# A two-layer transformer block: guards and attention sums leave PSUM in another way, PSUM banks are shared by all steps, and the steps are reordered

### What is the reference?

```python
# layer 0: evidence from a context, three experts, a gate
nx = layer_norm(x) * gamma + beta
evidence = softmax((nx @ Wq) @ (ctx @ Wk).T * 128**-0.5) @ (ctx @ Wv)
combined = concat([nx, evidence, anchor])
routed = sum_e(router_probs[e] * (silu(combined @ e_w1[e] + e_b1) @ e_w2[e] + e_b2))
x = x + sigmoid(silu(combined @ gate_w1 + gate_b1) @ gate_w2 + gate_b2) * (routed @ out_w + out_b)

# layer 1: self attention, cross attention (16 heads of width 8), MLP
c6 = silu(c) @ W_mod + b_mod                       # shift, scale, gate, twice
q, k, v = split(modulate(ln(x)) @ W_qkv)
x = x + gate_a * (softmax(q @ k.T * 8**-0.5) @ v @ W_proj)
q, (k, v) = ln(x) @ W_qc, split(ln(context) @ W_kvc)
x = x + softmax(q @ k.T * 8**-0.5) @ v @ W_cproj
x = x + gate_m * (gelu(modulate(ln(x)) @ W_mlp1) @ W_mlp2)
```

### Which lines change?

The guards are transposed in f32 and split into a bf16 part and a rest as they leave PSUM, on 16 partitions, in place of being split in SBUF before a bf16 transpose; the second part now lies 32 partitions further, and the selecting matrix with it. The mix is divided by its denominators as it leaves PSUM (all three thirds, 384 columns), and the thirds are added afterwards in SBUF. Every claim of a PSUM bank now chooses among all eight the one whose last reader stands earliest in the list. TensorE no longer repeats a wait that an earlier one covers. Ten matmuls of the identity by itself, read by nobody, stand at the front of TensorE's work. The lists START, ITEM, SIDE_WORK and END have a new order; of them only the beginning of START and ITEM are shown. `rows` moves into a part of another tile.

```diff
 START = [
-    ("kq_w",), ("kq", 0), ("v0", 0), ("kq", 1), ("hat", 0), ("hat_out", 0), ("s0", 0), ("hat", 1), ("begin", 0, 0),
...
+    ("stats", 0), ("warm", 6), ("stats", 1), ("warm", 4), ("kq_w_out",), ("kq_w",), ("hat_out", 0), ("v0", 0),
+    ("kq", 0), ("v0_out", 0), ("hat", 0), ("hat_out", 1), ("kq", 1), ("norm", 0), ("s0", 0), ("kq_out", 0),
...
 ITEM = [
-    ("scores", 1, 0), ("scores_out", 1, 0), ("probs1", 0, 0), ("scores_out", 1, 1), ("probs1_out", 0, 0),
-    ("scores", 1, 1), ("scores", 1, 2), ("scores_out", 1, 2), ("probs1", 0, 1), ("scores", 1, 3),
-    ("probs1_out", 0, 1), ("scores_out", 1, 3), ("probs1", 0, 2), ("probs1_out", 0, 2), ("mix", -1), ("guard", 1),
-    ("mix_out", -1), ("probs1", 0, 3), ("probs1_out", 0, 3), ("guard_t", 1), ("guard_t_out", 1)]
+    ("scores", 1, 0), ("scores", 1, 1), ("scores_out", 1, 0), ("scores", 1, 2), ("probs1", 0, 0),
+    ("probs1_out", 0, 0), ("scores_out", 1, 1), ("scores_out", 1, 2), ("scores_out", 1, 3), ("probs1", 0, 1),
+    ("probs1_out", 0, 1), ("scores", 1, 3), ("probs1", 0, 2), ("probs1_out", 0, 2), ("mix", -1), ("mix_out", -1),
+    ("probs1", 0, 3), ("probs1_out", 0, 3), ("guard_t_out", 1), ("guard_t", 1)]
...
+            passed = {}
+
+            def after(sem, n):
+
+                if n > passed.get(sem.name, 0):
+                    pe.wait_ge(sem, n)
+                    passed[sem.name] = n
...
+            def warm_(n):
+
+                after(S["ident_made"], 1)
+                for _k in range(n):
+                    pe.matmul(banks[:, 7, 0:P], ident[:, :], ident[:, :], start=True, stop=True)
...
-                bank = [0, 1, 2][(i * NC + c) % 3]
-                o = claim(("scores", i, c), "scores_read", i * NC + c + 1, [bank])
+                o = claim(("scores", i, c), "scores_read", i * NC + c + 1, ALL)
...
             def guard_t_(i):
-                pe.wait_ge(S["guard_ready"], i + 1)
-                o = claim(("guard_t", i), "guard_t_ready", i + 1, free())
-                pe.transpose(o.bitcast(BF16)[:, 0:P], guard_pair[:, i % 2, :], ident_h[:, :])\
-                    .then_inc(S["guard_t_made"], 1)
+                after(S["scores_read"], NC * (i + 1))
+                o = claim(("guard_t", i), "guard_t_ready", i + 1, ALL)
+                pe.transpose(o[:, 0:P], guard[:, i % 2, :], ident[:, :]).then_inc(S["guard_t_made"], 1)
...
-                bank = [3, 4][(i * NC + c) % 2]
-                o = claim(("probs1", i, c), "p_high", i * NC + c + 1, [bank])
+                o = claim(("probs1", i, c), "p_high", i * NC + c + 1, ALL)
...
-                o = claim(("mix", i), "mix_read", i + 1, [5])
+                o = claim(("mix", i), "mix_read", i + 1, ALL)
...
-            def guard_(i):
-                dve.wait_ge(S["scores_read"], NC * (i + 1))
...
-                link(dve.tensor_copy(guard_pair[:, i % 2, 0:NH], guard[:, i % 2, :]))
-                dve.tensor_tensor(guard_pair[:, i % 2, NH:2 * NH], guard[:, i % 2, :], guard_pair[:, i % 2, 0:NH],
-                                  ALU.subtract).then_inc(S["guard_ready"], 1)
...
-                dve.tensor_copy(guard_t[:, i % 2, :], bank(("guard_t", i)).bitcast(BF16)[:, 0:P])\
-                    .then_inc(S["guard_t_ready"], 1)
+                o = bank(("guard_t", i))[0:NH, 0:P]
+                high, low = guard_t[0:NH, i % 2, :], guard_t[2 * NH:3 * NH, i % 2, :]
+                link(dve.tensor_copy(high, o))
+                dve.tensor_tensor(low, o, high, ALU.subtract).then_inc(S["guard_t_ready"], 1)
...
-                dve.reciprocal(rden[:], o[:, :, 3 * D])
-                dve.tensor_reduce(t, o[:, :, 0:3 * D].rearrange("p h (s d) -> p h d s", s=3), AX_X, ALU.add)\
-                    .then_inc(S["mix_read"], 1)
+                link(dve.reciprocal(rden[:], o[:, :, 3 * D]))
+                scaled = thirds.rearrange("p (h x) -> p h x", h=NH)
+                dve.tensor_tensor(scaled, o[:, :, 0:3 * D], rden[:, :].unsqueeze(2).to_broadcast([P, NH, 3 * D]),
+                                  ALU.mult).then_inc(S["mix_read"], 1)
                 dve.wait_ge(S["mix_read"], i + 1)
-                dve.tensor_tensor(t, t, rden[:, :].unsqueeze(2).to_broadcast([P, NH, D]), ALU.mult)\
-                    .then_inc(S["attn_ready"], 1)
+                dve.tensor_reduce(t, scaled.rearrange("p h (s d) -> p h d s", s=3), AX_X, ALU.add)                    .then_inc(S["attn_ready"], 1)
```

More of the change, by code:

```diff
@@ L64 @@
[L64 to L73, removed]
@@ new lines @@
+    ("norm", 1), ("hat", 1), ("begin", 0, 0), ("s0_out", 0), ("begin", 0, 1), ("kq_out", 1), ("p0", 0),
+    ("s0_out", 1), ("s0", 1), ("anchor",), ("p0_t", 0), ("anchor_out",), ("stats", 2), ("v0", 1), ("stats", 3),
+    ("begin", 0, 2), ("begin", 0, 3), ("ev", 0), ("w2_t", 0), ("p0", 1), ("p0_t_out", 0), ("p0_t", 1),
+    ("v0_out", 1), ("row_cols",), ("hidden", 0, 0), ("hidden", 0, 1), ("ev_out", 0), ("row_cols_out",),
+    ("w2_t_out", 0), ("norm", 2), ("w2_out", 0), ("hidden_out", 0, 0), ("hidden_out", 0, 1), ("w2_out_out", 0),
@@ new lines @@
+    ("rows",), ("router", 0), ("norm", 3), ("hidden", 0, 2), ("router_out", 0), ("p0_t_out", 1), ("rows_out",),
+    ("hat", 2), ("hidden_out", 0, 2), ("hidden", 0, 3), ("probs", 0), ("w2_t", 1), ("hat", 3),
+    ("hidden_out", 0, 3), ("hat_out", 2), ("probs_out", 0), ("hidden", 0, 4), ("w2_out_out", 1), ("values", 0),
+    ("hidden_out", 0, 4), ("ev_out", 1), ("router_p", 0), ("hidden", 0, 5), ("gate1", 0), ("w2_out", 1),
+    ("expert_out", 0), ("ev", 1), ("mod_out",), ("w2_t_out", 1), ("expert", 0), ("split",), ("expert", 1),
@@ new lines @@
+    ("expert_out", 1), ("values_out", 0), ("mod",), ("expert_out", 2), ("hidden_out", 0, 5), ("gate2", 0),
+    ("expert", 2), ("expert", 3), ("hidden", 1, 0), ("gate1", 1), ("hidden", 1, 1), ("hidden", 1, 2), ("hat", 4),
+    ("hidden", 1, 3), ("hat_out", 3), ("gate1_out", 0), ("expert_out", 3), ("delta", 0), ("gate2_out", 0),
+    ("proj", 0), ("stats", 4), ("proj", 1), ("hidden_out", 1, 0), ("hat_out", 4), ("values", 1), ("norm", 4),
+    ("hidden", 1, 4), ("sel", 0, 0), ("hidden_out", 1, 1), ("proj_out", 0), ("sel", 0, 1), ("values_out", 1),
@@ new lines @@
+    ("sel", 0, 2), ("hidden_out", 1, 2), ("sel", 0, 3), ("proj_out", 1), ("gate1_out", 1), ("sel", 1, 0),
+    ("sel_out", 0, 0), ("sel", 1, 1), ("router", 1), ("sel", 1, 2), ("sel", 1, 3), ("gate2", 1), ("sel_out", 0, 1),
+    ("sel_out", 0, 2), ("sel_out", 0, 3), ("scores", 0, 0), ("scores", 0, 1), ("hidden_out", 1, 3),
+    ("sel_out", 1, 0), ("hidden_out", 1, 4), ("scores", 0, 2), ("scores", 0, 3), ("scores_out", 0, 0),
+    ("sel_out", 1, 1), ("scores_out", 0, 1), ("hidden", 1, 5), ("guard_t", 0), ("scores_out", 0, 2),
@@ L96 @@
[L96 to L106, removed]
@@ L155 @@
-    (15, 19): [("mlp1", 0, 0)],
-    (15, 20): [("mlp1", 0, 1), ("norm", 9), ("mlp1_out", 0, 0), ("mlp1", 0, 2), ("mlp1", 0, 3)]}
-END = [
-    ("mlp2", 0, 0), ("mlp2", 0, 1), ("attn_t", 4), ("hat", 9), ("attn_proj_out", 4), ("attn_proj", 4),
[8 rows of a table removed]
+    (0, 1): [("values", 2), ("sel_out", 1, 3)],
+    (0, 2): [("router_out", 1), ("hidden_out", 1, 5)],
+    (0, 3): [("probs", 1)],
+    (0, 4): [("guard_t_out", 0), ("values_out", 2)],
+    (0, 11): [("expert", 4), ("probs_out", 1), ("router_p", 1), ("expert_out", 4)],
@@ new lines @@
+    (0, 13): [("expert", 5), ("expert", 6), ("expert", 7), ("expert_out", 5)],
+    (0, 14): [("expert_out", 6), ("expert_out", 7)],
+    (1, 3): [("gate2_out", 1)],
+    (1, 6): [("delta", 1)],
+    (1, 7): [("stats", 5)],
+    (1, 8): [("norm", 5), ("hat_out", 5)],
+    (1, 11): [("hat", 5)],
+    (1, 15): [("proj", 2)],
+    (1, 16): [("values", 3), ("proj_out", 2), ("proj", 3), ("sel", 2, 0)],
+    (1, 17): [("proj_out", 3)],
+    (1, 18): [("sel_out", 2, 0), ("sel_out", 2, 1), ("sel", 2, 1), ("values_out", 3), ("sel_out", 2, 2),
+        ("sel_out", 2, 3), ("sel", 2, 2), ("sel_out", 3, 0), ("sel", 2, 3), ("sel", 3, 0)],
@@ new lines @@
+    (1, 19): [("sel_out", 3, 1), ("sel", 3, 1), ("sel", 3, 2)],
+    (1, 20): [("sel", 3, 3)],
+    (2, 1): [("sel_out", 3, 2)],
+    (2, 11): [("sel_out", 3, 3)],
+    (5, 1): [("attn_t_out", 0)],
+    (5, 4): [("attn_t", 0)],
+    (5, 8): [("attn_proj_out", 0)],
+    (5, 9): [("attn_y_out", 0), ("attn_proj", 0)],
+    (5, 11): [("stats", 6)],
+    (5, 12): [("attn_y", 0), ("proj", 4)],
+    (5, 13): [("proj_out", 4)],
+    (5, 18): [("sel_out", 4, 0)],
+    (6, 1): [("sel", 4, 0)],
+    (6, 2): [("sel_out", 4, 1), ("sel", 4, 1), ("sel_out", 4, 2), ("norm", 6)],
@@ new lines @@
+    (6, 3): [("sel", 4, 2)],
+    (6, 4): [("sel", 4, 3)],
+    (6, 6): [("hat", 6), ("hat_out", 6)],
+    (6, 7): [("sel_out", 4, 3)],
+    (6, 9): [("proj_out", 5)],
+    (6, 11): [("sel_out", 5, 0)],
+    (6, 12): [("proj", 5)],
+    (6, 16): [("sel", 5, 0), ("sel", 5, 1)],
+    (6, 17): [("sel_out", 5, 1), ("sel", 5, 2), ("sel_out", 5, 2), ("sel", 5, 3), ("sel_out", 5, 3)],
+    (8, 18): [("proj", 6)],
+    (9, 1): [("attn_t", 1)],
```

(139 more changed lines are left out.)

120 lines of the change are left out of this document (29 added, 91 removed), and 14 rows, old and new, of the table END.

### What did one profiled run look like?

The page is one execution under the profiler, slowest core; times in us unless marked ns, Lnnn a source line. Parts: engine busy times, 40 slices in busy tenths (PEclk is TensorE's granted clock), DMA queues, the critical chain, the costliest instruction groups (busy, mean ns, idle before and its releaser), DMA issues.

```text
span 226.1 us, 4301 instructions
## 1 busy us (share of the span) xinstructions
PE 191.5 (85%) x1479; PEld 128.8 (57%) x1479; DVE 148.9 (66%) x392; ACT 135.9 (60%) x290; POOL 108.8 (48%) x118
## 2 busy tenths in 40 slices
PE   1689999999999984788888959889987889879994
PEld 0457576794447782525555537556645557566582
DVE  6745384276436777635888873788986988865333
ACT  5047651905765741563777648777768877769560
POOL 1400969312300365153888642588654885967100
PEclk9999999999999999599999988999999999969999
DMA  6980000000005513022244221263230443200002
GB/s 174 397 350 1 3 0 0 1 3 0 0 11 111 113 26 69 3 46 46 42 95 91 58 46 23 63 131 66 50 82 14 105 96 82 49 1 0 3 0 93
DMA packets 7413, 14.39 MB, mean 64 GB/s; under 512 B 1504, under 2 KB 2016, under 8 KB 7392
## 3 DMA queue, kind: packets, MB, share of 16 engines
q1 hardware_dynamic: 7392, 14.12, 24.2%
HBM read 5.20 MB, written 0.52 MB: 25 GB/s over the span
## 4 chain that ended last, share of the span: by engine, by line
PE 60%; DVE 18%; issue 8%; DMA 5%; ACT 3%; SPq 2%; POOL 1%; DVEq 0%; ACTq 0%
DVE guard L983 6%; PE banks L414 5%; PE banks L560 5%; PE banks L489 4%; PE banks L490 4%; PE banks L677 4%; PE banks L656 4%; PE banks L680 4%; PE banks L613 3%; PE banks L738 3%; PE banks L621 3%; PE banks L747 3%; DMA arena<-in_ctx_turned_dram 3%; ACT slots L1161 2%; DMA diag<-slots 2%
## 5 line engine op out<-in xcount | busy, mean ns | idle before, releaser
L1266 POOL TENSOR_TENSOR arena<-arena 128x512 f16<-128x512 f32 x64 | 73.2, 1166 | 40.8 <-ACT arena L1175 40.6
L983 DVE TENSOR_REDUCE guard<-banks 128x4 f32<-128x512 f32 x64 | 41.6, 683 | 13.3 <-PE banks L656 13.1
L1172 ACT ACTIVATE arena<-banks 128x512 f32<-128x512 f32 x64 | 38.4, 601 | 19.6 <-PE banks L680 19.3
L1175 ACT ACTIVATE arena<-banks 128x512 f16<-128x512 f32 x64 | 38.5, 602 | 0.0
L677 PE MATMUL banks<-diag,slots 128*128 128x512 f32 x64 | 32.0, 500 | 3.3 <-DVE guard_t L1000 3.0
L656 PE MATMUL banks<-diag,slots 128*128 128x512 f32 x64 | 27.0, 462 | 2.9 <-DVE ctx_tok L928 1.3
L680 PE MATMUL banks<-guard_t,head_sel 128*128 128x128 bf16 x256 | 26.4, 228 | 0.0
L680 PEld LDWEIGHTS banks<-guard_t,head_sel 128*128 128x128 bf16 x256 | 15.1, 101 | 15.8 <-issue 14.4
L1110 ACT ACTIVATE arena<-banks,abias 128x128 f32<-128x128 f32 x56 | 15.5, 395 | 11.5 <-PE banks L520 6.2
L1161 ACT CAST slots<-banks 128x512 fp32r<-128x512 f32 x24 | 13.5, 590 | 12.0 <-PE banks L623 11.9
L621 PE MATMUL banks<-high,slot_sel 128*128 128x512 f32 x32 | 14.9, 466 | 5.8 <-DVE low L953 3.0
(11 more groups left out here) (156 smaller groups left out, 382.0 us busy)
## 6 DMA issues: line engine op xcount, KB each, us to landing
diag<-slots SPq DMA_DIRECT2D x48, 128.0 KB, 2.4
diag<-slots SPq DMA_DIRECT2D x32, 64.0 KB, 2.0
hidden_sb<-in_hidden_w_dram SPq DMA_DIRECT2D x1, 768.0 KB, 9.2
layer_sb<-in_layer_dram SPq DMA_DIRECT2D x1, 768.0 KB, 10.5
late_sb<-in_late_dram SPq DMA_DIRECT2D x1, 640.0 KB, 11.0
hidden_sb<-in_hidden_w_dram SPq DMA_DIRECT2D x1, 580.5 KB, 7.0
res<-in_x_dram SPq DMA_DIRECT2D x2, 256.0 KB, 4.4
arena<-in_ctx_turned_dram SPq DMA_DIRECT2D x1, 512.0 KB, 5.8
```

The costliest lines, as they stand in the source:

```text
L983: dve.tensor_reduce(guard[:, i % 2, c * HC:(c + 1) * HC], by_batch(bank(("scores", i, c))), AX_X, ALU.max, negate=True).then_inc(S["scores ...
L1172: act.activation(pf[:, n % PR, :], bank(("probs1", i, c)), ACT.Exp, scale=SCALE1)
L1175: act.activation(ph[:, i % 2, c, :], bank(("probs1", i, c)), ACT.Exp, scale=SCALE1)\
L1266: pool.tensor_tensor(pl[:, i % 2, c, :], pf[:, n % PR, :], ph[:, i % 2, c, :], ALU.subtract)\
```

### How fast was the old version?

| what | value |
|---|---|
| median of three runs | 226.96 us (226.4 to 233.29) |
| profiled execution, its own time | 227.87 us |
| its span in the profile | 226.1 us |
| TensorE matmul busy | 191.5 us, 85% |
| VectorE busy | 148.9 us, 66% |
| ScalarE busy | 135.9 us, 60% |
| GpSimd busy | 108.8 us, 48% |
| granted TensorE clock, mean | 0.97 |

### Did it help?

Faster: a run takes 4.4% less time than it did.

The changed kernel takes 217.19 us (median of four runs, 215.5 to 220.23), a ratio to the kernel before of 0.9558 with a 95% interval of 0.947 to 0.9647. The ratio leaves out executions over 1.5% longer than the fastest of their kernel, so it is not the quotient of the two medians. 214 us with a range of 206 to 222 us had been forecast. The profiled execution took 216.46 us, its span is 214.7 us; the two profiled spans differ by 11.4 us, a little more than the medians do (9.8 us).

The account below looks back on a forecast made before the run. The prediction took the guard's round trip, with VectorE's subtraction held beside GpSimd's, to set the attention loop's period, no engine being saturated. It summed 227 - 6.8 - 3.5 - 1.5 - 1 = 214 us, range 206 to 222 us.

Parts of the forecast that it names:

- the guard's subtraction was held by GpSimd: Attention loop: VectorE's guard subtraction takes 1.05 us while GpSimd subtracts, 0.18 us when it rests; starting from PSUM avoids this.
- three score matmuls ahead would cover the guard's trip: Attention loop: with any bank free, TensorE has work during the guard's round trip, where it stood 0.84 us.
- The plain item of 4.9 to 5.0 us: Attention loop: expected length of an item without side work after the change, against 5.70 us before.
- GpSimd would be a floor there: Plain item: GpSimd's 4.67 us and TensorE's 4.56 us become the new floor, as VectorE needs about 4.2 us.
- 6.8 us from nine plain items: Attention loop: 0.75 us saved in each of some nine plain items, 6.8 us in all.
- 3.5 us from seven with side work: Attention loop: perhaps 0.5 us saved in each of the seven items that carry side work, 3.5 us in all.
- The mix's VectorE time taken as unchanged: Mix: the division reads PSUM and grows from 128 to 384 columns; its total VectorE time was counted as unchanged.
- 0.2 us for each of the new guard steps: Guard split on VectorE: both steps start from PSUM, estimated 0.2 us each, as for the unhindered 0.18 us.
- 1.5 us from the identity matmuls: Front: if they keep TensorE awake, about 1.5 us comes back in the first wide matmul and the values behind it.
- 1 us, for which no row was given: Rest of the reordering: given 1 us of saving.
- exposed layer norms could turn the sum: Layer norms: four more exposed waits of 3.9 us, 15.6 us, would eat the 12.8 us saved and give 230 us.
- 10.3 + 2.5 us: Forecast savings: 6.8 and 3.5 us in the items, then 1.5 us in front and 1 us from the remaining reordering.

### Why was the prediction right, and where it was not?

The main cause stands: the kernel became faster because VectorE no longer waits for GpSimd when it splits the guards; the new order of steps gains once this hold is gone, and not without. With only the old split in SBUF put back, the changed kernel took 228.13 us in place of 217.19 (ratio to the kernel before 1.003), and its two small steps took 0.73 and 1.08 us (medians) where they need 0.17. With GpSimd's subtraction, too, replaced by a memset they took 0.175 us (medians) and that kernel 214.55 us; three of these subtractions ran beside a memset and took 0.17 to 0.18 us. The new subtraction has one operand in PSUM and took 0.28 us while GpSimd was running.

The Trainium skill, "SBUF — State Buffer", section "Who interferes with whom", says that a VectorE instruction with two SBUF inputs contends with a GpSimd instruction that reads SBUF, and not with one that only writes it; the section "Summary: rules for kernel authors" of that page says that the second one to issue is blocked until the first has finished. The traces agree: the old subtraction took 1.08 us beside GpSimd's subtraction and ended 0.04 us behind it, and it took 0.17 us beside a memset.

Point by point:

- That the guard's subtraction was held by GpSimd, and that reading PSUM frees it: right.
- That three score matmuls ahead would cover the guard's trip: right for the wait, and small in the plain items. With the old order of steps and all else changed, TensorE waited 9.1 us for the guard in place of 2.1, the 15 items took 118.57 us, and the kernel 221.45 us (0.9703); with the new order the items take 111.85 us and the kernel 217.19 us. Of these 6.7 us the seven plain items, those without layer work slipped in, give 1.3 (5.42 to 5.23 us on average) and the items with side work 5.4. The order alone, with the old guards, brought nothing: VectorE counts as busy for 5.76 of 5.90 us there. So the two need each other; the freed guards bring 0.38 us a plain item in the old order (5.80 to 5.42, with the banks and the mix) and 0.96 us in the new one (6.19 to 5.23).
- The plain item of 4.9 to 5.0 us: reached by two of seven (4.99 and 4.93 us); their mean is 5.23 us. That GpSimd would be a floor there: wrong. With its work in the same item down from 4.63 to 2.51 us the item stayed at 4.99 us and the kernel took 217.69 us. That TensorE would be one: only in part. It is busy 3.67 us in one of these two items and 4.83 in the next. In the first, and in two others of the seven, the chain that ended last runs through the transfers that fill `diag`, an operand of the scores: SyncE issues four of them in a row, about 0.6 us each, and the next scores start when the last has landed, 3.65 us after its issue here. The forecast did not count this path.
- 6.8 us from nine plain items and 3.5 us from seven with side work: mis-sized both ways. The seven plain intervals from one copy of a turned guard to the next give 4.0 us, 0.57 us each in place of 0.75; the eight with side work give 9.1 us. Two of these make up 5.9 us: the second (20.10 to 17.52 us) and the seventh (12.20 to 8.92 us). The new order with the old guards has them too, at 16.77 and 8.90 us, so they do not come from the guards; the old order with the new guards has 18.28 and 10.75 us. What the forecast had put at 0.5 us an item for the side work was thus for the greater part the new placing of that work.
- The mix's VectorE time taken as unchanged: wrong, though no harm shows. Its three steps went from 248 + 491 + 479 ns to about 252 + 559 + 627. With only the old mix put back into the changed kernel, its last step is held to 674 ns on average and the time does not differ clearly: 218.06 against 217.19 us.
- 0.2 us for each of the new guard steps: they take 0.27 and 0.28.
- 1.5 us from the identity matmuls and 1 us, for which no row was given, from the rest of the order outside the items: this is the step that failed. The first matmuls did become shorter (1.13 in place of 2.04 us), but without the identity matmuls the kernel takes 218.14 us, a ratio of 0.956 to the kernel before against 0.9558 with them. VectorE's first copy of a turned guard out of PSUM came 1.6 us later than before, not earlier. In the new order it stands behind the scores of the second item, and those waited for a transfer that landed at about the same time as before: TensorE started them at 74.55 us, against 74.46 us before, having stood idle for 2.2 us. The quicker front did bring that transfer's issue forward, from 72.02 to 70.57 us (72.21 without the identity matmuls), but it took 3.94 us to land in place of 2.39. Where it landed in 2.39 us, in the changed kernel with the old guards, the scores started at 73.13 us. So about 1.5 us were there in the trace and were lost again by a late landing whose cause stays open; in the measured times no gain shows.
- That exposed layer norms could turn the sum: they did grow, from 3.9 to 7.6 us of TensorE's waits; these 3.7 us are a quarter of the 15.6 us that were said to turn it.

13.1 us saved in the items, 1.6 us lost before them and 0.2 us behind give, rounded, the 11.4 us between the two profiled spans; 10.3 + 2.5 us were forecast. The mechanism was right, but that the total came so close is in part luck: the items gave more than was counted, mainly through the side work, and the front gave nothing.

### What carries over to other kernels?

A small VectorE step that takes six times its usual time in some items and not in others (1.05 against 0.175 us here) may be held and not working: set its start and end beside GpSimd's instructions. Moving one operand into PSUM freed it, though it costs a little more by itself (280 against 175 ns here); with GpSimd's subtraction replaced by a memset the SBUF form, split right after the maxima, was the faster one (214.55 against 217.69 us). A new order of steps can be worth nothing until a held step in it is freed (228.13 us with the hold, 217.19 without), so try such changes together as well as alone.

### What did the runs show of the hardware?

- Not only the subtraction with its two SBUF operands was held: so was the cast of the same 128x16 tile, with a single SBUF operand, from 174 ns to a median of 729 and at most 843 with the old guards in the new order. A memset of GpSimd held the cast as well (461 ns, ended 0.03 us behind the memset), but not the subtraction. Two held steps in a row each waited for a GpSimd instruction of their own where these followed one another without a gap (0.77 and 1.08 us). The profile counts the whole hold as busy time of VectorE.
- GpSimd paid little for it: its subtraction took 1166 ns before and 1164 ns after.
- The transfers that fill `diag` do not always land in the same time. In each trace the last of a group of four mostly landed 2.0 to 3.1 us after its issue, but one to five groups of 20 took 3.3 to 4.3 us. Behind one such landing (4.29 us), in the kernel without the identity matmuls, TensorE waited 2.1 us, and that plain item took 7.67 us, where the changed kernel took 5.21. What makes a landing late stays open.
- TensorE's clock fell during a hole in its work and came back only after it. In the kernel after, a wait of 5.38 us for a layer norm lies between 84 and 94 us; the granted clock of the next five microseconds is 0.74 on average, though TensorE is busy throughout, and then 1.00 again. The 0.74 is a mean of the two levels: 0.50 (1.2 of 2.4 GHz) from 94 to 96 us and 1.00 from 97 us on:

```profile
84.00:94.00 10.00, 4.00 (x32) 2.90 (x31) 8.44 (x27) 2.66 (x5) 3.71 (x4) 0.79 0.24 54
94.00:99.00 5.00, 5.00 (x53) 3.84 (x52) 2.20 (x5) 4.03 (x9) 1.58 (x2) 0.74 0.02 3
99.00:104.00 5.00, 4.93 (x24) 3.32 (x23) 3.98 (x7) 3.72 (x8) 2.52 (x3) 1.00 0.16 39
```
